# Handing split queries and keys back part by part, and a reordered last slot, in a two-layer attention and expert kernel

**Profile.** How to read it: one execution, slowest core, us unless ns; L and a number is a source line. 1 busy time by engine, 2 the same in 40 slices (tenths; PEclk the granted TensorE clock), 3 DMA queues, 4 the chain that set the end, 5 groups by cost and what they waited for, 6 DMA issues and landing times.

```text
span 2480.4 us, 52415 instructions
## 1 busy us (share of the span) xinstructions
PE 1943.3 (78%) x16390; PEld 1247.7 (50%) x16391; DVE 1708.2 (69%) x4514; ACT 1356.6 (55%) x2969; POOL 1328.3 (54%) x1808
## 2 busy tenths in 40 slices
PE   3678778787877569996588888888888888888453
PEld 1455555555555359996244444444444444444232
DVE  3567777777777432221689999889999999997222
ACT  1245554455555334443377777777777777776311
POOL 1145555555555521112247777777767777665645
PEclk6799998889999879998599999999999999999766
DMA  6122322222222123442222222222222222221143
GB/s 188 50 75 67 84 83 65 81 70 84 66 83 80 48 92 123 121 127 76 51 56 75 80 71 69 74 76 79 68 69 78 75 79 64 60 70 44 49 146 115
DMA packets 172250, 199.26 MB, mean 80 GB/s; under 512 B 32158, under 2 KB 135918, under 8 KB 172016
## 3 DMA queue, kind: packets, MB, share of 16 engines
q1 hardware_dynamic: 157680, 165.87, 23.8%
q0 software_dynamic: 14336, 30.50, 4.0%
HBM read 120.11 MB, written 79.27 MB: 80 GB/s over the span
## 4 chain that ended last, share of the span: by engine, by line
PE 36%; DVE 18%; DMA 14%; issue 12%; ACT 7%; SPq 7%; POOL 6%; ACTq 0%; POOLq 0%; DVEq 0%
DVE MX L1345 8%; PE CS L838 5%; PE OB L855 5%; PE CS L1027 5%; PE AB L816 5%; PE AB L1015 4%; DMA max_dram<-MTS 3%; DMA QS<-max_dram 3%; SPq L480 3%; DMA parts_dram<-PARTS 3%; ACT PT L702 3%; DMA QS<-parts_dram 2%; PE AB L820 2%; SPq L475 2%; POOL QK L1638 2%
## 5 line engine op out<-in xcount | busy, mean ns | idle before, releaser
L1345 DVE TENSOR_REDUCE MX<-AB 128x2 f32<-128x512 f32 (+1 forms) x1408 | 925.5, 680 | 193.2 <-PE AB L816 90.9
L702 ACT ACTIVATE PT<-CS 128x512 f32<-128x512 f32 x1408 | 761.4, 603 | 175.1 <-PE CS L838 146.5
L838 PE MATMUL CS<-QS,KM 128*128 128x256 bf16 (+1 forms) x3072 | 528.9, 266 | 9.6 <-DMA QS<-max_dram 3.7
L816 PE MATMUL AB<-KM,QS 96*128 96x512 bf16 x1024 | 385.3, 393 | 52.6 <-DVE MX L1345 19.6
L855 PE MATMUL OB<-PT,VB 128*32 128x256 f32 (+1 forms) x6144 | 387.3, 369 | 0.0
L838 PEld LDWEIGHTS CS<-QS,KM 128*128 128x128 bf16 x3072 | 275.7, 100 | 176.3 <-ACT PT L702 45.1
L855 PEld LDWEIGHTS OB<-PT,VB 128*32 128x32 f32 x6144 | 165.7, 109 | 147.4 <-issue 68.7
L816 PEld LDWEIGHTS AB<-KM,QS 96*128 96x128 bf16 x1024 | 99.5, 97 | 188.6 <-DVE MX L1345 97.8
L1703 POOL DMA_INDIRECT xs<-H,SIDX x128 | 136.0, 1062 | 76.5 <-DVE SIDX L1438 43.2
L1648 POOL TENSOR_TENSOR RMS<-RMS,NHALF 128x32 f32<-128x32 f32 x32 | 174.5, 5452 | 2.7
L1505 DVE TENSOR_TENSOR OT<-CS,KM 128x256 f32<-128x256 f32 x71 | 30.1, 425 | 206.4 <-PE CS L1027 206.4
(11 more groups left out here) (265 smaller groups left out, 3655.6 us busy)
## 6 DMA issues: line engine op xcount, KB each, us to landing
parts_dram<-PARTS SPq DMA_DIRECT2D x192, 128.0 KB
QS<-parts_dram SPq DMA_DIRECT2D x384, 64.0 KB
MB<-mod_dram SPq DMA_DIRECT2D x64, 320.0 KB, 3.4
xs<-KM SPq DMA_DIRECT2D x32, 385.0 KB, 3.3
KU<-parts_dram SPq DMA_DIRECT2D x64, 192.0 KB
KM<-xs SPq DMA_DIRECT2D x71, 128.0 KB, 2.2
ys<-OT SPq DMA_DIRECT2D x71, 128.0 KB, 1.7
KU<-parts_dram SPq DMA_DIRECT2D x64, 128.0 KB
```

The costliest lines, as they stand in the source:

```text
L702: nc.scalar.activation(PT[:, (2 * G + kb) % 4, g0 * w:g1 * w], CS[n % 3][:, :], ACT.Exp).then_inc(e_exp.sem, 1)
L816: mm(bank[:, :].rearrange("p (j t) -> p j t", j=2), QS[0:ROWS, o, c, q * P:q * P + P], KM[0:ROWS, o, j:j + 2, c, :], start=True, stop=True ...
L838: x = mm(CS[n % 3][:, g * w:g * w + w], KM[:, o, j, c, kb * P:kb * P + P], QS[:, o, c, T - w:T], start=(g == 0), stop=bool(L), skip_group_ ...
L1345: v.tensor_reduce(dst, src, AX.X, ALU.max).then_inc(e_amax.sem, 1)
```

**Timings so far.**

| | us |
|---|---|
| time, median of 3 (2487.53 to 2494.57) | 2490.38 |
| the profiled execution | 2482.36 |
| its span | 2480.4 |
| TensorE busy | 1943.3 (78%) |
| VectorE busy | 1708.2 (69%) |
| ScalarE busy | 1356.6 (55%) |
| GpSimd busy | 1328.3 (54%) |
| span from 100 to 770 us (layer 0): TensorE / VectorE busy | 539.57 / 501.88 |
| span from 1150 to 2250 us (layer 1): TensorE / VectorE busy | 917.43 / 960.70 |

**Reference program.**

```python
for L in range(2):                      # x: 32 x 256 tokens x 128
    h = layernorm(x) * (1 + ca) + sa
    x = x + ga * attention_L(h)         # L0: 16 heads of 8, rope, causal; L1: 32 heads of 4, differential
    h = layernorm(x) * (1 + cb) + sb
    x = x + gb * experts_L(h)           # L0: top 2 of 8; L1: top 1 of 8 with a capacity
# attention, float32 results expected:
q, k, v = h @ Wq, h @ Wk, h @ Wv
p = softmax(q @ k.T)                    # L0 with a causal mask
o = p @ v
```

**Patch.** The event that counts finished writes of the parts is split in three, one for each part. The writes of the parts are issued as each part is made, and the blocks that need a part are read back once that part is in DRAM; query blocks with the same source are read by one transfer with a repeated source, three transfers for six. In the last slot the last group's value products stand first in TensorE's list, and the evacuation of OB stands first in ScalarE's. The masked key copies move from slots 7, 8, 8 and 9 to slots 7, 7, 9 and 9 in layer 1 and forward within slot 9 in layer 0; the placement of rows (place part 1) moves behind them. The negated maxima are taken between slot 8 and slot 9.

```diff
--- before.py
+++ after.py
@@ -250,7 +250,8 @@
         e_qkps, e_cos, e_qkrot, e_sin, e_qk = (event("e_qkps"), event("e_cos", 2, 0), event("e_qkrot", 1, 0),
                                                event("e_sin", 2, 0), event("e_qk"))
         e_split = event("e_split", 4)
-        e_pout, e_qs, e_ku = event("e_pout", 3, by=16), event("e_qs", 6, by=16), event("e_ku", 3, by=16)
+        e_pout = [event(f"e_pout{part}", by=16) for part in range(3)]
+        e_qs, e_ku = event("e_qs", 3, by=16), event("e_ku", 3, by=16)
         e_km = event("e_km", 2, 4)
         e_vps, e_v = event("e_vps"), event("e_v")
         e_amm, e_amax = event("e_amm", *AUNITS), event("e_amax", *AUNITS)
@@ -460,26 +461,39 @@
                         keep_x(i - 2)
                     if s1:
                         b, o = i + 2, (ph + 2) % 3
-                        wait(sp, e_split, L, b)
-                        wait(sp, e_qs, L, b - 3)
-                        wait(sp, e_ku, L, b - 3, own=w_sp)
-                        for part in range(3):
+                        def part_out(part):
+                            wait(sp, e_split, L, b, (1, 3, 4)[part])
                             sp.dma_start(parts_dram[o, :, part].rearrange("q p t -> p q t"),
                                          PARTS[:, part, :].rearrange("p (q t) -> p q t", q=2)
-                                         ).then_inc(e_pout.sem, 16)
-                        wait(sp, e_pout, L, b, own=w_sp)
-
-                        wait(sp, e_km, L, b - 1, own=w_sp)
-                        for t0, n in ((0, 3), (3, 2), (5, 1)):
+                                         ).then_inc(e_pout[part].sem, 16)
+
+                        def keys_in(t0, n):
                             src = parts_dram[o, 1, TERMS_K[t0]:TERMS_K[t0] + n]
                             sp.dma_start(KU[PAIR * t0:PAIR * (t0 + n), :, :].rearrange("p c t -> p (c t)"),
                                          src.rearrange("a (r c) t -> (a r) (c t)", c=NC8)).then_inc(e_ku.sem, 16)
+
+                        def queries_in(t0, n):
+                            src = parts_dram[o, 0, TERMS_Q[t0]].rearrange("(r c) t -> r (c t)", c=NC8)
+                            sp.dma_start(QS[PAIR * t0:PAIR * (t0 + n), o, :, :].rearrange("p c t -> p (c t)"),
+                                         src.unsqueeze(0).to_broadcast([n, PAIR, NC8 * T])).then_inc(e_qs.sem, 16)
+
+                        wait(sp, e_qs, L, b - 3)
+                        wait(sp, e_ku, L, b - 3, own=w_sp)
+                        part_out(0)
+                        part_out(1)
+                        wait(sp, e_pout[0], L, b, own=w_sp)
                         wait(sp, e_cmm, L, b - 3)
                         wait(sp, e_amm, L, b - 3, own=w_sp)
-                        for t in range(NT):
-                            sp.dma_start(QS[PAIR * t:PAIR * (t + 1), o, :, :].rearrange("p c t -> p (c t)"),
-                                         parts_dram[o, 0, TERMS_Q[t]].rearrange("(r c) t -> r (c t)", c=NC8)
-                                         ).then_inc(e_qs.sem, 16)
+                        wait(sp, e_km, L, b - 1, own=w_sp)
+                        queries_in(0, 3)
+                        keys_in(5, 1)
+                        part_out(2)
+                        wait(sp, e_pout[1], L, b, own=w_sp)
+                        queries_in(3, 2)
+                        keys_in(3, 2)
+                        wait(sp, e_pout[2], L, b, own=w_sp)
+                        keys_in(0, 3)
+                        queries_in(5, 1)
 
                 def load_gb(b):
 
@@ -607,6 +621,8 @@
                             if s == 0:
                                 tok(i - 1, 1)
                         G = group_of(L, s) if s3 else None
+                        if s3 and s == SLOTS - 1:
+                            evac(i, GROUPS[L] // 2 - 1)
                         if L == 0:
                             chores(i, ph, s)
                         if G is not None:
@@ -619,8 +635,6 @@
                             numerators(i, G, 1)
                             if G >= 2 and G % 2 == 0:
                                 evac(i, G // 2 - 1)
-                    if s3:
-                        evac(i, GROUPS[L] // 2 - 1)
                 def chores(i, ph, s):
 
                     s1, s2, s3, s4, s5, s6 = stages(i)
@@ -667,7 +681,7 @@
                     if s1 and s == 4 - L:
 
                         wait(act, e_qk, L, i + 2)
-                        wait(act, e_pout, L, i + 1)
+                        wait(act, e_pout[0], L, i + 1)
                         nc.scalar.activation(PARTS[:, 0, :], QK[:, :], ACT.Copy).then_inc(e_split.sem, 1)
                     if s == 1 and L == 1 and (not isinstance(i, int) or i + 3 < NB):
                         weigh(i + 3)
@@ -681,6 +695,7 @@
                     if s1 and s == 5 - L:
 
                         wait(act, e_split, L, i + 2, 2)
+                        wait(act, e_pout[1], L, i + 1)
                         nc.scalar.activation(PARTS[:, 1, :], RES[:, :], ACT.Copy).then_inc(e_split.sem, 1)
                     if s2 and s == 9:
                         wait(act, e_nmT, L, i + 1)
@@ -883,6 +898,10 @@
 
                     pending = None
                     for s in range(SLOTS):
+                        if s == SLOTS - 1 and pending is not None:
+                            values(i, ph, pending, 0)
+                            values(i, ph, pending, 1)
+                            pending = None
                         if s4 and s < GROUPS[L] // 4:
                             turn_out(2 * s)
                         G = group_of(L, s) if s3 else None
@@ -980,7 +999,7 @@
                             scores(i, ph, G, 2)
                         for u in units[1:2]:
                             max_unit(i + 1, (ph + 1) % 3, u)
-                        drain = pending is not None and (G is not None or s == SLOTS - 1)
+                        drain = pending is not None and G is not None
                         if G is not None and L:
                             scores(i, ph, G, 3)
                         for u in units[2:]:
@@ -1300,6 +1319,7 @@
                     if s1 and (s, k) == (5, 0 if L else 3):
 
                         wait(dve, e_split, L, i + 2, 3)
+                        wait(dve, e_pout[2], L, i + 1)
                         v.tensor_tensor(PARTS[:, 2, :], RES[:, :], PARTS[:, 1, :], ALU.subtract
                                         ).then_inc(e_split.sem, 1)
                     if s5 and (5, 2) <= (s, k) <= (8, 0):
@@ -1314,12 +1334,13 @@
                         v.tensor_tensor(YG[:, :, :], MI[:, 0:T].rearrange("p (q d) -> p q d", q=QB),
                                         MB[:, 0, :].unsqueeze(1).to_broadcast([P, QB, D]), ALU.mult
                                         ).then_inc(e_yg.sem, 1)
-                    if s5 and (s, k) == (9, 1):
+                    if s5 and (s, k) == (9, 2):
                         place(i - 2, 1)
-                    if s1 and (s, k) in (((9, 2), (9, 3)) if L == 0 else ((7, 3), (8, 1), (8, 3), (9, 0))):
+                    masked = [(7, 1), (7, 3), (9, 0), (9, 1)] if L else [(9, 0), (9, 1)]
+                    if s1 and (s, k) in masked:
 
                         b, o = i + 2, (ph + 2) % 3
-                        j = [(7, 3), (8, 1), (8, 3), (9, 0)].index((s, k)) if L else k - 2
+                        j = masked.index((s, k))
                         if j == 0:
                             wait(dve, e_ku, L, b)
                             wait(dve, e_cmm, L, b - 3)
```

**Outcome.** The kernel now needs 10.1% more time.

The changed kernel takes 2744.21 us (median, 2735.09 to 2752.42) beside 2492.48 us for the kernel before. The ratio is 1.1009, with a 95% interval from 1.0963 to 1.1055: 252 us slower.

The account below looks back on a forecast made before the run. The prediction took the parts' DRAM round trip to bound layer 0 and a nearly full VectorE layer 1; 2490 - 45 - 22 = 2423, said as 2425 us for what other waits take back, range 2385 to 2468.

Parts of the forecast that it names:

- about one write after part 2: Layer 0 parts round trip through DRAM: last reads issued near 539.8 to 540.6 instead of 543.85, some 3 us earlier.
- its parts come back in time: Layer 1, 34.5 us a step: nearly full on VectorE, so the return of its parts through DRAM does not hold it up.
- 45 and 22: Forecast gains in us: layer 0 some 45 by 30 steps, layer 1 some 22 by 32 steps (0.5 to 0.9 each).
- The layer 0 term: Layer 0, parts 0 and 1 taken out of the DRAM chain: 1.3 to 1.9 us of a 23 us step, some 45 us.
- the masking of the keys: Layer 0: keys still have to be masked, twice 0.7 us, behind the negated maxima, so not all 3 us count.
- The way to the other side that was named: Both layers: evacuation delays the maxima's DRAM way 0.6 us more than gained; some 0.3 us a step, near 2505; slower 0.06.

**Why the prediction was wrong.**

**The cause.** The change made the kernel 252 us slower where 67 us less were forecast. The loss comes from the two query reads that fetch three blocks and two blocks from one source in one transfer. Their access pattern has 3 or 2 as its outermost count. With only these replaced by one read per block, the changed kernel took 2443.8 us instead of 2744.2 us, 2.1% faster than before instead of 10.1% slower. With only these put into the kernel before, it took 2660.8 us instead of 2498.0 us. And with an outermost count of 3 and 2 but no repeated source (padding behind the parts so that two key reads have it, single query reads) the changed kernel took 2779.9 us instead of 2443.8. The small packets on the queue show the engines: 4800 fewer in the changed kernel and 1728 fewer in the padded one, exactly what comes out if each transfer leaves one on every engine that carries it and these transfers have 3 and 2 engines instead of 16. While the padded kernel waited for its reads the share of the 16 DMA engines at work was 0.21, the work of 3.4 of them; in the kernel before it was 0.73 while the parts were written and 0.55 while they were read.

The Trainium skill states this, in "DMA: Bandwidth & Descriptors", section "Rules for kernel authors": an outermost dimension of fewer than 16, such as a leading repeat of c copies, confines the whole transfer to at most c engines. Its section "Why a DMA increments its semaphore by 16 and not by 1" adds that the count of engines is the largest number up to 16 that divides the outermost counts of both sides, which would be 3 (for 3 and 48) and 2 (for 2 and 32) here. The packet counts agree exactly, and the measured share of 0.21 is near 3 of 16 with the other traffic of the core on top.

**The step that failed.** The prediction put the last reads "about one write after part 2" (the part that is made last), with the write at what the writes took before: 2.9 us from the first issue until the reads could start. That is the term that failed. It gave the write of part 2 a duration that held when no read stood ahead of it, and it had no term at all for how the new reads with a repeated source are spread over the DMA engines. The last key read was indeed issued one write after part 2, but that write took 5.9 us, where it takes 2.25 with single reads in the same places; it was issued behind such a read. The keys then needed 4.0 us, against some 3.6 with single reads. So a layer 0 step became some 3.3 us longer instead of 1.3 to 1.9 us shorter: the layer took 850.3 us instead of 747.3.

**Layer 1 was called safe because "its parts come back in time".** That rested on the kernel before. Putting the repeated reads behind all key reads left it true (1089.5 against 1086.4 us). In the changed order the last key reads depend on a write behind a repeated read, and the first key copy, moved forward within slot 7 of VectorE's fixed list, stood for 4.1 us in the step shown, with the maxima behind it. Layer 1 took 1235.6 us against 1086.4, the larger half of the loss. How much of it the earlier place of the copy adds to the late transfer no run separates; with single reads and the same places it took 1070.2 us.

**The mechanisms without the repeated sources were right in direction and too large in size.** With single reads the changed kernel took 2443.8 us, inside the forecast's 2385 to 2468, but the two layers gained 21.1 and 16.2 us, where 45 and 22 were forecast. In layer 0 the earlier transfers alone gave 28.4 us. The layer 0 term was mis-sized. It took 1.3 to 1.9 us a step out of TensorE's wait, which the profile puts down to the query reads, and named the masking of the keys as what limits the gain. But in the kernel before the two masked key copies ended only 0.44 us before TensorE started (mean of the 32 items, from the timelines; 0.3 us in the step that the forecast was read from, 545.66 and 545.95), so most of that wait stood behind the copies too. With the transfers alone TensorE starts 0.1 us behind the copies in all 32 items, and its idle time at this place fell only from 78.2 to 66.5 us. The moved slots took 11.0 us in layer 0 when alone and 7.3 us on top of the transfers; the forecast gave them no term there. The waits show where it sits, not how much of the 11.0 us it makes: moved forward, the key copies stand on VectorE for reads that are not yet in (57.1 us against 20.2 with only the moves in the last slots, 55.2 against 18.8 on top of the earlier transfers), and the routing behind them comes later. The spans are single executions.

**The way to the other side that was named was not the one that happened.** It was the evacuation in front of the copy of the maxima. The trace shows that it does stand there (in layer 1 the copy starts 0.5 us after the evacuation has started), but with the moves in the last slots alone the kernel took 0.9976 of the time before, so this costs less than the slots give.

**What to carry to other kernels.**

Before merging small transfers into one with a repeated or a strided leading dimension, look at the outermost count of both sides: with 3 or 2 there, a transfer of 192 or 128 KB ran on that few DMA engines and took longer than the single reads it replaced. What it delays is not only its own data: the transfers issued behind it took longer too, one of 128 KB and one of 16 KB, and the loss was larger with such reads in front of a write on which a round trip depends (10.1%) than with them behind all reads of the keys (6.5%). The number of small packets on the queue, on the page of the profile, told here on how many engines the transfers ran. A duration from the trace may be carried to a new transfer only if its shape, not just its size, is the same; and a copy moved earlier in an engine's fixed list turns a transfer that is not yet in into a stall of everything behind it (with only the moves in the last slots VectorE waited 81.4 us for the keys, 32.0 before).

**What the runs showed of the hardware that was not expected.**

- Three transfers took longer than six: in layer 0, with the repeated sources in the kernel before, the queries were in 8.5 us after the first issue instead of 4.8.
- The count of packets under 512 B went with the number of DMA engines that carry a transfer: merging five reads into two took away 4800 in 64 items, and 3072 is what two transfers on 16 engines each would have taken away.
- A wait that the profile puts down to a transfer can stand behind something else as well: in layer 0 of the kernel before TensorE's waits named the query reads, and the key copies had ended only 0.44 us earlier in the mean.
- A write of 16 KB issued behind such reads was followed by its dependent read after 6.25 us instead of 2.14, and a write of 128 KB took 5.89 us instead of 2.25: here the later transfers of the queue did not pass the slow ones.
- Issuing such a transfer takes longer as well, 0.66 to 0.73 us on SyncE against 0.42 for a single read.
- TensorE's granted clock fell where TensorE stood. In the step shown of the changed kernel it was 1.00 from 522 to 526 us and 0.63 from 526 to 531, in which TensorE was busy 0.15 us; over the span it was 0.877 in the changed kernel and 0.919 before. A part of the loss, not isolated, may run over it: TensorE was busy 1997.5 us against 1943.3 for the same work. In the two stretches of the padded kernel in which everything waited for the reads it was 0.76 and 0.80.
